# Low-rank tiles, split down-projections and a new order of gate products and routing in a four-stage recurrent and mixture-of-experts kernel

## The chip, the cores and the metric

One core of one Trainium2 chip. The metric is the device time of one launch in microseconds (us), measured on that core.

## The reference

Input x is (32, 128, 128): 32 sequences (b), 128 steps (s), 128 features (d). Four residual stages, all in float32:

```python
x = x + L0(x, cond, ...)   # gated recurrence along s
x = x + L1(x, cond, ...)   # experts
x = x + L2(x, fside, fside, cond[:, None, :], W, fc_bias)   # linear layer with a low-rank part per sequence
x = x + L3(x, cond, itok)  # mask times x
```

- L0: f = sigmoid(x W_f + b_f), i = sigmoid(x W_i + b_i), both divided by their sum; candidate = x W_h + b_h; products of f along s (a cumulative sum of logarithms), a weighted cumulative sum of i * candidate, and the initial hidden state decayed.
- L1: two shared experts, silu(x s_w1) * (x s_w3) s_w2, halved; eight routed experts gelu(x r_w1) r_w2, each times its gate. The gates are the two largest of eight sigmoid scores (with a bias in the choice), normalised to a sum of one, zero elsewhere. All of it is divided by 4.
- L2: gelu(x W + x v u^T / (128 * 16) + fc_bias + cond), with v = u = fside of its sequence, 128 x 16.
- L3: a 0/1 mask per sequence and feature, so the last residual is a gain of 1 or 2.

## The kernel before

Features lie on the 128 partitions. The 32 sequences are worked in GROUPS = 8 groups of GB = 4, so a group is a tile of 128 x N with N = 512 columns. One program per engine is written out by hand, with semaphores; each engine works strictly in the order written.

**The products (TensorE, L800 to L975).** For group g, `step(g)` (L917) issues:
1. `shared_up(g, 1)`, then `linear(g - 1)` (L907, the four products of the group before with its four effective weights w_eff, from x2 into bank LINEAR), then `shared_up(g, 2)` and `(g, 3)`. `shared_up(g, 0)` was issued in the step before.
2. `shared_down(g, 0)` and `(g, 1)` into the accumulator ACC.
3. For g >= 2 `route(g + 1)` (L874: the router scores in four column tiles of the array), then `gates_pre(g + 2)` (L822: the three gate products of L0, f32); for g = 1 the other way round.
4. `shared_down(g, 2)` and `(g, 3)`, `up(g, 0..4)`, then `expert_down(g, e)` (L901) for e = 0 to 7, with `up(g, e + 5)` behind each of the first three. Ahead of `expert_down(g, 6)` stand `lowrank(g + 1)` (L831, one product of v and u with 64 rows in use, u block-diagonal, the rest of the partitions zero) and `shared_up(g + 1, 0)`.

`shared_up` and `up` go through `split_product` (L802): x1 and the weights are each split into a high and a low part of type fp32r, and three passes (hi*hi L804, lo*hi L805, hi*lo L806) are accumulated. Down, gate, low-rank and linear products are plain f32, one call, two instructions.

**ScalarE (L239 to L370).** Per group g >= 1 with a next one: table of log and exp, `inverses(g + 1)` (L254: log_sum, inv_sum), silu table, `silus(g)` (L288; behind the second silu `output(g - 2)` L311 writes out_sb), `split_x1(g + 1)` (L284: x1_hi, a Copy), sigmoid table, `scores(g + 1)` (L275), `sigmoids(g + 2)` (L243), gelu table, eight `gelu(g, e)` (L298) with `linear(g - 1)` (L302, the gelu of L2) behind the second.

**GpSimd (L372 to L419).** new_info (L384), scaled (L390), x_decay (L397), x1_lo (L402), gate_sum (L409), one of each per group. Four memsets at the start clear v_in and u_in, and the low-rank loads wait for them (L214).

**VectorE (L421 to L798).** `start(g)` (L725): `effective(g)` (L583, w_eff from bank LOWRANK), `normalize(g + 1)` (L425: forget_norm, rate), `suffix_product(g + 1)` (L433, a scan), `residual2(g - 1)` (L576, x2 from ACC and x1), `shared(g, 0)` (L561), `decay_product(g + 1)`, `shared(g, 1)`, `scaled_sum(g + 1)`, `shared(g, 2)`, `residual1(g + 1)` (L468, x1), `shared(g, 3)`. Then `experts(g)` (L743): `turn_scores`, `top_first`, `one_first` of group g + 1, `candidates(g + 2)` (L473), and `expert(g, 0..7)` (L567, h_gated = gelu times gate) with the other small steps of the choice of experts of g + 1 between them. Group 1 has its own start, `second_start` (L702), and group 0 `first_step` (L671).

**SyncE (L183 to L236).** One DMA queue in the order written: per group g >= 2 `store(g - 2)` (waits for out_sb), `load_lowrank(g + 1)`, `spread_gates(g)` (L195: the gates go to DRAM and come back spread over 128 partitions in four transfers).

Of the kernel before, what the change touches and what calls it, by code (L numbers as in the profile page):

```python
# [4 lines left out]
B, S, D = 32, 128, 128  # L5
R = 16
# [9 lines left out]
SU = SHARED * 2  # L16
NH = 6
HALF = N // 2

WF, WI, WH = 0, 1, 2  # L20
W1, W3, WR = 0, SU, 2 * SU
# [15 lines left out]
def build(nc, xT, small_in, vT, uD, itok, gatesT, s1T, s3T, s2T, r1T, r2T, wlT, outT):  # L37
# [5 lines left out]
    with ExitStack() as ctx:  # L43
# [8 lines left out]
        w_hi = sb("w_hi", [128, UPS, 128], F32R)  # L52
        w_lo = sb("w_lo", [128, UPS, 128], F32R)
        w_down = sb("w_down", [128, SU + E, 128])
        w_lin = sb("w_lin", [128, 128])
        small = sb("small", [128, SMALL])
        router = small[:, ROUTER:ROUTER + 2 * TILE].rearrange("p (h e) -> p h e", h=2)
        cond = small[:, COND:COND + B]
# [54 lines left out]
        silu = [sb(f"silu{p}", [128, N]) for p in range(2)]  # L113
        h_shared = sb("h_shared", [128, SU, N])
        h_gated = [sb(f"h_gated{p}", [128, N]) for p in range(NH)]
        x2 = sb("x2", [128, N])

        v_in = [sb(f"v_in{p}", [128, 128]) for p in range(2)]
        u_in = [sb(f"u_in{p}", [128, N]) for p in range(2)]
        w_eff = [sb(f"w_eff{p}", [128, N]) for p in range(2)]  # L120
        x3 = sb("x3", [128, N])
        x2_gain = sb("x2_gain", [128, N])
        out_sb = sb("out_sb", [128, N])

        bank = [ctx.enter_context(nc.psum_tensor(f"bank{i}", [128, N], F32)) for i in range(8)]
        ACC, ROUTE, LINEAR = bank[5], bank[6], bank[7]

        LOWRANK = bank[0]
        PAIRS = ((bank[1], bank[2]), (bank[3], bank[4]), (bank[0], bank[1]), (bank[2], bank[3]))
        GATE_BANKS = (bank[4], bank[0], bank[1])  # L130
        UP = (bank[2], bank[3], bank[4], bank[0], bank[1], bank[2], bank[3], bank[4])

        LAST = (bank[7], bank[6], bank[0], bank[1])

        wg_loaded, small_loaded, consts_loaded = sem("wg_loaded"), sem("small_loaded"), sem("consts_loaded")
        tok_loaded = sem("tok_loaded")
# [26 lines left out]
        gate_step, gates_T_ready = sem("gate_step"), sem("gates_T_ready")  # L163
        shared_mm, silu_ready, h_shared_ready = sem("shared_mm"), sem("silu_ready"), sem("h_shared_ready")
        expert_mm, gelu_ready, h_gated_ready, down_mm = sem("expert_mm"), sem("gelu_ready"), sem("h_gated_ready"), sem("down_mm")
        x2_ready = sem("x2_ready")
        lowrank_mm, w_eff_ready, linear_mm = sem("lowrank_mm"), sem("w_eff_ready"), sem("linear_mm")
        act2_ready, x3_ready, out_ready = sem("act2_ready"), sem("x3_ready"), sem("out_ready")
# [14 lines left out]
        @block.sync  # L183
        def _(sp):
            def load_x(c):
                a, b = X_CHUNKS[c]
                sp.dma_start(x_all[:, a * N:b * N], xT[:, a * N:b * N]).then_inc(x_loaded[c], 16)

            def load_lowrank(g):
                if g >= 2:  # L190
                    sp.wait_ge(lowrank_mm, g - 1)
                sp.dma_start(v_in[g % 2][0:GB * R], vT[:, g * D:(g + 1) * D]).then_inc(v_loaded[g % 2], 16)
                sp.dma_start(u_in[g % 2][0:GB * R], uD[:, cols(g)]).then_inc(u_loaded[g % 2], 16)

            def spread_gates(g):  # L195
                sp.wait_ge(gates_T_ready, g + 1)
                sp.dma_start(gate_dram[g].rearrange("c (b t) -> b c t", b=GB), gate_T[:]).then_inc(gate_stored, 16)
                sp.wait_ge(gate_stored, 16 * (g + 1))
                if g >= 2:
                    sp.wait_ge(h_gated_ready, E * (g - 1))  # L200
                for q in range(E // 2):
                    pair = gate_dram[g, 2 * q:2 * q + 2].rearrange("e t -> (e t)")
                    sp.dma_start(gates[g % 2][:, 2 * q * N:2 * (q + 1) * N],
                                 pair.partition_broadcast(128)).then_inc(gates_loaded[g % 2][q], 16)

            def store(g):
                sp.wait_ge(out_ready, g + 1)
                sp.dma_start(outT[:, cols(g)], out_sb[:]).then_inc(out_stored, 16)

            load_x(0)  # L210
            load_x(1)
            sp.dma_start(w_raw[:, W1:W3, :], s1T).then_inc(s1_loaded, 16)
            sp.dma_start(w_raw[:, W3:WR, :], s3T).then_inc(s3_loaded, 16)
            sp.wait_ge(pool_ready, 3)  # L214
# [24 lines left out]
        def _(act):  # L239
# [58 lines left out]
            def gelu(g, e):  # L298
                act.wait_ge(expert_mm, E * g + e + 1)
                nc.scalar.activation(UP[e][:], UP[e][:], ACT.Gelu).then_inc(gelu_ready, 1)  # L300

            def linear(g):  # L302
                act.wait_ge(linear_mm, g + 1)
                if g == 0:
                    act.wait_ge(setup_step, SETUP_STEPS)
                for j in range(GB):
                    last = nc.scalar.activation(LINEAR[:, j * S:(j + 1) * S], LINEAR[:, j * S:(j + 1) * S], ACT.Gelu,
                                                bias=bias2[:, GB * g + j:GB * g + j + 1])
                last.then_inc(act2_ready, 1)
# [28 lines left out]
            for g in range(GROUPS):  # L338
# [10 lines left out]
                    split_x1(g + 1)  # L349
                if nxt:  # L350
                    load_table("sigmoid_and_others")
                    if g >= 1:
                        scores(g + 1)
                    if g + 2 < GROUPS:
                        sigmoids(g + 2)
                load_table("gelu_and_others")
                for e in range(E):
                    gelu(g, e)
                    if e == 1 and g >= 1:
                        linear(g - 1)  # L360
                if g == 0:
                    split_x1(1)
                    load_table("sigmoid_and_others")
                    scores(1)
# [8 lines left out]
        def _(pool):  # L373
            nc.gpsimd.memset(ones[:], 1.0).then_inc(pool_ready, 1)
            nc.gpsimd.memset(gate_cols[:], 0.0).then_inc(padding_ready, 1)
            for p in range(2):
                nc.gpsimd.memset(v_in[p][:], 0.0)
                last = nc.gpsimd.memset(u_in[p][:], 0.0)
                last.then_inc(pool_ready, 1)

            def new_infos(g):
                pool.wait_ge(inv_sum_ready, g + 1)
# [27 lines left out]

            pool.wait_ge(x1_lo_ready, 1)
            gate_total(1)
            for g in range(GROUPS - 1):
                new_infos(g + 1)
                scale(g + 1)
                add_x(g + 1)
                split_x1(g + 1)
                if g + 2 < GROUPS:
                    gate_total(g + 2)  # L419

        @block.vector  # L421
        def _(dve):
# [158 lines left out]
                    .then_inc(x2_ready, 1)  # L581

            def effective(g):  # L583
                dve.wait_ge(lowrank_mm, g + 1)
# [4 lines left out]
                nc.vector.scalar_tensor_tensor(seq(w_eff[g % 2]), seq(LOWRANK), 1.0 / (D * R),  # L589
                                               w_lin[:].unsqueeze(1).to_broadcast([128, GB, 128]), ALU.mult, ALU.add)\  # L590
                    .then_inc(w_eff_ready, 1)

            def residual3(g):
                dve.wait_ge(act2_ready, g + 1)
# [147 lines left out]

            def experts(g):  # L743
                nxt = g + 1 < GROUPS
                if nxt:
                    turn_scores(g + 1)
                    top_first(g + 1)
                    one_first(g + 1)
                if g + 2 < GROUPS:
                    candidates(g + 2)  # L750
                expert(g, 0)
                if nxt:
                    top_second(g + 1)
# [47 lines left out]
        def _(pe):  # L801
# [29 lines left out]
            def lowrank(g):  # L831
# [6 lines left out]
                nc.tensor.matmul(LOWRANK[:], v_in[g % 2][:], u_in[g % 2][:], start=True, stop=True)\  # L838
                    .then_inc(lowrank_mm, 1)

            def shared_up(g, s):
                if g == 0 and s == 0:
# [57 lines left out]

            def expert_down(g, e):  # L901
                k = E * g + e
                pe.wait_ge(h_gated_ready, k + 1)
                nc.tensor.matmul(ACC[:], w_down[:, SU + e, :], h_gated[k % NH][:], start=False, stop=(e == E - 1))\  # L904
                    .then_inc(down_mm, 1)
# [11 lines left out]
            def step(g):  # L917
# [5 lines left out]
                shared_up(g, 3)  # L923
                shared_down(g, 0)
                shared_down(g, 1)
                if g >= 2 and nxt:
                    route(g + 1)
                if g + 2 < GROUPS:
                    gates_pre(g + 2)
                if g == 1:  # L930
                    route(2)
                shared_down(g, 2)
                shared_down(g, 3)
                for e in range(5):
# [23 lines left out]
            pe.wait_ge(pool_ready, 3)  # L958
            keep_clock(4)
            pe.wait_ge(log_cum_ready, 1)  # L960
            keep_clock(10)
# [68 lines left out]
```

## Time and profile before

| | us |
|---|---|
| median of 3 runs | 238.08 |
| lowest, highest | 237.6, 239.1 |
| profiled execution, its own time | 238.1 |
| profiled execution, span from first to last instruction | 236.2 |
| busy TensorE, VectorE, ScalarE, GpSimd | 226.4, 182.8, 145.2, 46.0 |

Times in the rows are counted from the start of the span. Busy times of TensorE include modelled ends of pipelined products, so the distance from one start to the next tells more than a duration. A duration of VectorE or ScalarE has a tail of some hundredths in it, in which the next instruction has begun.

### The profile page before, as it was taken

The numbers are of one execution on the slowest core, as the hardware profiler recorded it, in microseconds if no ns is written. First come the engines' busy times: TensorE is split into PE (matmuls) and PEld (weight loads), VectorE is DVE, ScalarE is ACT, GpSimd is POOL, SyncE is SP. The second block draws the span as 40 slices with busy tenths as digits, with TensorE's granted clock in tenths as the row PEclk, the third lists the DMA queues.
The fourth block names the chain that finished last, engine by engine and source line by source line (L and its number), as shares of the span: only waits on it lengthen the run. The fifth ranks groups of instructions, "written<-read, shape, count | busy, mean of one in ns | idle before, by whom it ended". The sixth has DMA issues, their size and how long they took to land.

```text
span 236.2 us, 2814 instructions
## 1 busy us (share of the span) xinstructions
PE 226.4 (96%) x848; PEld 138.3 (59%) x848; DVE 182.8 (77%) x421; ACT 145.2 (61%) x244; POOL 46.0 (19%) x45
## 2 busy tenths in 40 slices
PE   8978999997999999999999999999999999999993
PEld 8475655464454756557465756557475756475652
DVE  3498998999988967979687968979677966842634
ACT  2685577852687467575777567575777468425731
POOL 2002043432210342024400342024401330000000
PEclk9999999999999999999999999999999999999999
DMA  6960057000190029001650038002640037002711
GB/s 199 352 228 3 1 136 258 0 1 0 53 316 1 0 92 344 5 0 58 176 205 4 0 108 332 0 3 66 215 160 0 0 137 288 16 0 111 301 47 46
DMA packets 10128, 25.17 MB, mean 107 GB/s; under 512 B 1408, under 2 KB 3456, under 8 KB 9984
## 3 DMA queue, kind: packets, MB, share of 16 engines
q1 hardware_dynamic: 9680, 24.71, 30.1%
q10 hardware_dynamic: 432, 0.27, 0.4%
q8 instruction: 7, 0.11, 0.2%
q14 instruction: 9, 0.07, 0.1%
HBM read 22.36 MB, written 2.62 MB: 106 GB/s over the span
## 4 chain that ended last, share of the span: by engine, by line
PE 61%; DVE 22%; DMA 6%; issue 5%; ACT 4%; SPq 1%; DVEq 0%; POOL 0%; ACTq 0%; POOLq 0%
PE bank L904 17%; PE bank L804 8%; PE bank L806 8%; PE bank L805 8%; PE bank L872 7%; PE bank L828 6%; DVE h_gated L574 4%; DMA gates<-gate_dram 4%; DMA gate_dram<-gate_T 2%; DVE h_shared L564 2%; PE bank L838 2%; PE bank L810 2%; PE bank L913 2%; DVE forget_norm L427 2%; ACT L241 1%
## 5 line engine op out<-in xcount | busy, mean ns | idle before, releaser
L804 PE MATMUL bank<-x_hi,w_hi 128*128 128x512 f32 x128 | 69.9, 546 | 1.4 <-DVE inp_cand L478 0.8
L904 PE MATMUL bank<-h_gated,w_down 128*128 128x512 f32 x128 | 62.8, 599 | 1.0 <-DVE h_gated L574 0.6
L574 DVE TENSOR_TENSOR h_gated<-bank,gates 128x512 f32<-128x512 f32 x64 | 42.7, 683 | 12.9 <-ACT bank L300 6.5
L300 ACT ACTIVATE bank<-bank 128x512 f32<-128x512 f32 x64 | 35.5, 592 | 27.9 <-PE bank L806 27.3
L806 PE MATMUL bank<-x_lo,w_hi 128*128 128x512 f32 x128 | 50.7, 396 | 0.0
L805 PE MATMUL bank<-x_hi,w_lo 128*128 128x512 f32 x128 | 50.6, 395 | 0.0
L241 ACT ACT_TABLE_LOAD x34 | 43.6, 1283 | 1.3 <-PEq L1022 0.7
L294 ACT ACTIVATE silu<-bank 128x512 f32<-128x512 f32 x32 | 19.1, 597 | 38.5 <-PE bank L806 33.4
L804 PEld LDWEIGHTS bank<-x_hi,w_hi 128*128 128x128 f32 x128 | 24.2, 189 | 17.5 <-issue 11.8
L904 PEld LDWEIGHTS bank<-h_gated,w_down 128*128 128x128 f32 x128 | 23.4, 189 | 18.8 <-issue 9.1
L805 PEld LDWEIGHTS bank<-x_hi,w_lo 128*128 128x128 f32 x128 | 24.2, 189 | 14.3 <-issue 11.0
L872 PE MATMUL bank<-h_shared,w_down 128*128 128x512 f32 x64 | 30.4, 597 | 0.6 <-DVE h_shared L564 0.6
L806 PEld LDWEIGHTS bank<-x_lo,w_hi 128*128 128x128 f32 x128 | 24.0, 188 | 5.8
L564 DVE SCALAR_TENSOR_TENSOR h_shared<-silu,bank 128x512 f32<-128x512 f32 x32 | 21.5, 671 | 3.5 <-ACT silu L294 3.4
L828 PE MATMUL bank<-x_all,w_gate 128*128 128x512 f32 x48 | 23.3, 619 | 0.1
L384 POOL TENSOR_TENSOR new_info<-inp_cand,inv_sum 128x512 f32<-128x512 f32 x7 | 9.8, 1406 | 68.6 <-ACT inv_sum L260 68.6
L872 PEld LDWEIGHTS bank<-h_shared,w_down 128*128 128x128 f32 x64 | 11.9, 189 | 12.6 <-issue 10.1
L828 PEld LDWEIGHTS bank<-x_all,w_gate 128*128 128x128 f32 x48 | 8.9, 198 | 10.3 <-issue 8.8
L409 POOL TENSOR_TENSOR gate_sum<-forget,inp 128x512 f32<-128x512 f32 x7 | 8.9, 1270 | 26.5 <-DVE x_lo L651 18.3
L452 DVE TENSOR_TENSOR_SCAN scaled_cum<-scan_mask,scaled 128x516 f32<-128x516 f32 x8 | 13.6, 1704 | 0.0
L402 POOL TENSOR_TENSOR x_lo<-x,x_hi 128x512 fp32r<-128x512 f32 x7 | 8.9, 1271 | 21.9 <-ACT x_hi L286 21.9
L810 PE MATMUL bank<-ones 128*128 128x128 f32 x70 | 10.8, 320 | 2.4 <-DVE log_cum L447 1.4
(102 smaller groups left out, 231.9 us busy)
## 6 DMA issues: line engine op xcount, KB each, us to landing
gates<-gate_dram SPq DMA_DIRECT2D x32, 512.0 KB, 5.7
out_T<-out_sb SPq DMA_DIRECT2D x7, 256.0 KB, 2.0
x_all<-in_xT SPq DMA_DIRECT2D x1, 1280.0 KB, 9.4
u_in<-in_uD SPq DMA_DIRECT2D x8, 128.0 KB, 3.1
x_all<-in_xT SPq DMA_DIRECT2D x3, 256.0 KB, 4.1
w_raw<-in_r1T SPq DMA_DIRECT2D x1, 512.0 KB, 5.5
w_down<-in_r2T SPq DMA_DIRECT2D x1, 512.0 KB, 7.0
gate_dram<-gate_T SPq DMA_DIRECT2D x8, 64.0 KB
```

Of the source, the lines that this page charges most:

```text
L241: nc.scalar.preload_act_table_set(name)
L294: nc.scalar.activation(silu[s % 2][:], PAIRS[s][0][:], ACT.Silu).then_inc(silu_ready, 1)
L300: nc.scalar.activation(UP[e][:], UP[e][:], ACT.Gelu).then_inc(gelu_ready, 1)
L564: nc.vector.scalar_tensor_tensor(h_shared[:, s, :], silu[s % 2][:], 1.0 / SHARED, PAIRS[s][1][:], ALU.mult, ALU.mult).then_inc(h_shared_re ...
L574: tt(h_gated[k % NH][:], UP[e][:], gates[g % 2][:, e * N:(e + 1) * N], ALU.mult).then_inc(h_gated_ready, 1)
L804: nc.tensor.matmul(out, w_hi[:, w, :], hi, start=True, stop=False)
L805: nc.tensor.matmul(out, w_lo[:, w, :], hi, start=False, stop=False)
L806: return nc.tensor.matmul(out, w_hi[:, w, :], lo, start=False, stop=True)
L810: nc.tensor.matmul(LINEAR[:, 0:128], ones[:], ones[:], start=True, stop=True)
L828: nc.tensor.matmul(GATE_BANKS[n][:], w_gate[:, n, :], x_all[:, cols(g)], start=True, stop=True)\
L872: nc.tensor.matmul(ACC[:], w_down[:, s, :], h_shared[:, s, :], start=(s == 0), stop=False)
L904: nc.tensor.matmul(ACC[:], w_down[:, SU + e, :], h_gated[k % NH][:], start=False, stop=(e == E - 1))\
```

## The change

**Down-projections.** For groups 1 to 6 the last two (LATE = 2) routed experts go through three f32r passes. Their weights are split once, in group 0: `down_hi` on ScalarE behind the sixth gelu, `down_lo` on GpSimd. Per group, ScalarE copies h_gated 6 and 7 to `gated_hi` behind the eight gelus, and GpSimd subtracts to get `gated_lo` behind gate_total. Each high copy waits for its h_gated and, from the second time on, for the products that read the buffer before; each product waits for its high and then its low part.

```diff
+            def gated_high(g, i):
+                act.wait_ge(h_gated_ready, E * (g + 1) - LATE + i + 1)
+                if g >= 2:
+                    act.wait_ge(down_mm, E * g - LATE + i + 1)
+                nc.scalar.activation(gated_hi[:, i, :], h_gated[(E * (g + 1) - LATE + i) % NH][:], ACT.Copy)\
+                    .then_inc(gated_hi_ready, 1)
...
                 for e in range(E):
                     gelu(g, e)
                     if e == 1 and g >= 1:
                         linear(g - 1)
+                    if e == 5 and g == 0:
+                        act.wait_ge(down_loaded, 32)
+                        nc.scalar.activation(down_hi[:], w_down[:, SU + E - LATE:], ACT.Copy).then_inc(down_split, 1)
+                if 1 <= g < GROUPS - 1:
+                    for i in range(LATE):
+                        gated_high(g, i)
...
+            def gated_low(g, i):
+                pool.wait_ge(gated_hi_ready, LATE * (g - 1) + i + 1)
+                nc.gpsimd.tensor_tensor(gated_lo[:, i, :], h_gated[(E * (g + 1) - LATE + i) % NH][:],
+                                        gated_hi[:, i, :].bitcast(F32), ALU.subtract).then_inc(gated_lo_ready, 1)
...
                 if g + 2 < GROUPS:
                     gate_total(g + 2)
+                if g == 0:
+                    pool.wait_ge(down_split, 1)
+                    nc.gpsimd.tensor_tensor(down_lo[:], w_down[:, SU + E - LATE:], down_hi[:].bitcast(F32), ALU.subtract)\
+                        .then_inc(down_split, 1)
+                else:
+                    for i in range(LATE):
+                        gated_low(g, i)
...
             def expert_down(g, e):
                 k = E * g + e
+                i = e - (E - LATE)
+                if i >= 0 and 1 <= g < GROUPS - 1:
+                    pe.wait_ge(down_split, 2)
+                    pe.wait_ge(gated_hi_ready, LATE * (g - 1) + i + 1)
+                    nc.tensor.matmul(ACC[:], down_hi[:, i, :], gated_hi[:, i, :], start=False, stop=False)
+                    nc.tensor.matmul(ACC[:], down_lo[:, i, :], gated_hi[:, i, :], start=False, stop=False)
+                    pe.wait_ge(gated_lo_ready, LATE * (g - 1) + i + 1)
+                    nc.tensor.matmul(ACC[:], down_hi[:, i, :], gated_lo[:, i, :], start=False, stop=(e == E - 1))\
+                        .then_inc(down_mm, 1)
+                    return
```

**Low-rank row tiles.** u is block-diagonal, so rows 0 to 31 touch only the first 256 columns and rows 32 to 63 only the last 256. The product becomes two, each in a row tile of its own (32 rows, 256 columns) and with a bank of its own: bank 0 and LINEAR, which now lie side by side as `two_banks`. w_lin is loaded twice as wide, and `effective` reads both banks in one instruction. From group 2 on the product also waits for x3 of two groups before, which reads LINEAR. The memsets of v_in and u_in go, with the two waits for them.

```diff
+                if g >= 2:
+                    pe.wait_ge(x3_ready, g - 1)
+                for h in range(2):
+                    rows = slice(h * ROWS, (h + 1) * ROWS)
+                    nc.tensor.matmul(two_banks[:, h, 0:PAIR], v_in[g % 2][rows, :], u_in[g % 2][rows, h * PAIR:(h + 1) * PAIR],
+                                     start=True, stop=True, tile_position=(h * ROWS, 0)).then_inc(lowrank_mm, 1)
```

**Order.** In groups 2 to 5 TensorE issues `gates_pre(g + 2)` ahead of `route(g + 1)`, as it did in group 1. ScalarE runs `sigmoids(g + 2)` ahead of `scores(g + 1)`, and VectorE `candidates(g + 2)` ahead of `turn_scores`, `top_first` and `one_first` of g + 1.

```diff
-                if g >= 2 and nxt:
-                    route(g + 1)
                 if g + 2 < GROUPS:
                     gates_pre(g + 2)
-                if g == 1:
-                    route(2)
+                if g >= 1 and nxt:
+                    route(g + 1)
```

## Rows read from the trace of the kernel before

**Rows 1.** The page: shares of the chain by engine, and TensorE's clock by slice
```profile
PE 61%; DVE 22%; DMA 6%; issue 5%; ACT 4%; SPq 1%; DVEq 0%; POOL 0%; ACTq 0%; POOLq 0%
PEclk9999999999999999999999999999999999999999
```

**Rows 2.** The chain of waits, 124 to 161 us: start, length, what
```profile
124.13 0.23 PE bank L805
...
128.73 0.86 PE bank L838 x2
...
134.11 0.89 PE bank L913 x8
...
139.52 0.36 PE bank L879 x8
139.88 2.77 PE bank L828 x6
...
160.51 0.89 PE bank L913 x8
```

**Rows 3.** Timeline, hand-over 3 to 4: start, length, engine, line, output<-inputs
```profile
126.79 1.28 ACT L241 ACT_TABLE_LOAD   x1
126.93 1.25 DVE L574 TENSOR_TENSOR h_gated<-bank,gates 128x512 f32<-128x512 f32 x2
...
128.84 0.63 ACT L260 ACTIVATE inv_sum<-log_sum 128x512 f32<-128x512 f32 x1
...
129.55 1.29 POOL L384 TENSOR_TENSOR new_info<-inp_cand,inv_sum 128x512 f32<-128x512 f32 x1 [11.84 <-ACT inv_sum L260]
129.63 0.69 DVE L589 SCALAR_TENSOR_TENSOR w_eff<-bank,w_lin 128x512 f32<-128x512 f32 x1 [1.44 <-PE bank L838]
...
130.24 1.16 DVE L427 TENSOR_TENSOR forget_norm<-forget,inv_sum 128x512 f32<-128x512 f32 x1
...
131.43 0.43 DVE L430 TENSOR_SCALAR rate<-forget_norm 128x512 f32<-128x512 f32 x1
...
133.04 0.67 DVE L580 SCALAR_TENSOR_TENSOR x<-bank,x 128x512 f32<-128x512 f32 x1
...
133.95 1.05 PE L913 MATMUL bank<-x,w_eff 128*128 128x128 f32 x8
```

**Rows 4.** Groups by line: the copy into fp32r on ScalarE (busy us, mean ns)
```profile
L286 ACT ACTIVATE x_hi<-x 128x512 fp32r<-128x512 f32 x7 | 4.4, 629 | 6.9 <-DVE x L471 6.9
```

**Rows 5.** One line's instructions, L427: min, median, max in ns
```profile
L427 DVE TENSOR_TENSOR forget_norm<-forget,inv_sum x8: 692/1156/1755, 11.4 to 183.0; 128x512 f32<-128x512 f32 x8
```

**Rows 6.** Timeline, group 0, GpSimd and VectorE
```profile
30.57 2.10 POOL L384 TENSOR_TENSOR new_info<-inp_cand,inv_sum 128x512 f32<-128x512 f32 x1 [8.71 <-ACT inv_sum L260]
...
31.47 1.75 DVE L427 TENSOR_TENSOR forget_norm<-forget,inv_sum 128x512 f32<-128x512 f32 x1
```

**Rows 7.** Timeline, hand-over 1 to 2
```profile
74.90 1.25 DVE L574 TENSOR_TENSOR h_gated<-bank,gates 128x512 f32<-128x512 f32 x2
...
81.15 1.05 PE L913 MATMUL bank<-x,w_eff 128*128 128x128 f32 x8
```

**Rows 8.** Timeline, group 6
```profile
187.42 1.27 ACT L316 ACTIVATE out_sb<-x,gain 128x128 f32<-128x128 f32 x4
...
195.67 1.07 ACT L300 ACTIVATE bank<-bank 128x512 f32<-128x512 f32 x2
...
197.43 0.69 DVE L574 TENSOR_TENSOR h_gated<-bank,gates 128x512 f32<-128x512 f32 x1 [1.39 <-DMA gates<-gate_dram]
```

**Rows 9.** Timeline of VectorE, group 4, ahead of its first expert
```profile
143.06 1.10 DVE L513 TENSOR_TENSOR one<-ranked,first 128x32 f32<-128x32 f32 x1
...
145.72 0.69 DVE L574 TENSOR_TENSOR h_gated<-bank,gates 128x512 f32<-128x512 f32 x1 [0.78 <-ACT bank L300]
```

**Rows 10.** Timeline of SyncE's queue at the start: the first low-rank load
```profile
2.60 0.57 SPq L192 DMA_DIRECT2D v_in<-in_vT  x1
```

**Rows 11.** Timeline of ScalarE, group 0: the seventh gelu
```profile
40.68 0.58 ACT L300 ACTIVATE bank<-bank 128x512 f32<-128x512 f32 x1 [0.98 <-PE bank L806]
```

More of the change, by code:

```diff
@@ L18 @@
 HALF = N // 2
+LATE = 2
 WF, WI, WH = 0, 1, 2
@@ L54, in build @@
         w_down = sb("w_down", [128, SU + E, 128])
-        w_lin = sb("w_lin", [128, 128])
+        down_hi = sb("down_hi", [128, LATE, 128], F32R)
+        down_lo = sb("down_lo", [128, LATE, 128], F32R)
+        w_lin = sb("w_lin", [128, 2 * S])
         small = sb("small", [128, SMALL])
@@ L115, in build @@
         h_gated = [sb(f"h_gated{p}", [128, N]) for p in range(NH)]
+        gated_hi = sb("gated_hi", [128, LATE, N], F32R)
+        gated_lo = sb("gated_lo", [128, LATE, N], F32R)
         x2 = sb("x2", [128, N])
-        v_in = [sb(f"v_in{p}", [128, 128]) for p in range(2)]
-        u_in = [sb(f"u_in{p}", [128, N]) for p in range(2)]
+        v_in = [sb(f"v_in{p}", [GB * R, 128]) for p in range(2)]
+        u_in = [sb(f"u_in{p}", [GB * R, N]) for p in range(2)]
         w_eff = [sb(f"w_eff{p}", [128, N]) for p in range(2)]
@@ L123, in build @@
         out_sb = sb("out_sb", [128, N])
-        bank = [ctx.enter_context(nc.psum_tensor(f"bank{i}", [128, N], F32)) for i in range(8)]
-        ACC, ROUTE, LINEAR = bank[5], bank[6], bank[7]
-        LOWRANK = bank[0]
+        two_banks = ctx.enter_context(nc.psum_tensor("two_banks", [128, 2, N], F32))
+        bank = [two_banks[:, 0, :]] + [ctx.enter_context(nc.psum_tensor(f"bank{i}", [128, N], F32)) for i in range(1, 7)]
+        ACC, ROUTE, LINEAR = bank[5], bank[6], two_banks[:, 1, :]
+        ROWS, PAIR = 2 * R, 2 * S
         PAIRS = ((bank[1], bank[2]), (bank[3], bank[4]), (bank[0], bank[1]), (bank[2], bank[3]))
@@ L131, in build @@
         UP = (bank[2], bank[3], bank[4], bank[0], bank[1], bank[2], bank[3], bank[4])
-        LAST = (bank[7], bank[6], bank[0], bank[1])
+        LAST = (LINEAR, bank[6], bank[0], bank[1])
         wg_loaded, small_loaded, consts_loaded = sem("wg_loaded"), sem("small_loaded"), sem("consts_loaded")
@@ L165, in build @@
         expert_mm, gelu_ready, h_gated_ready, down_mm = sem("expert_mm"), sem("gelu_ready"), sem("h_gated_ready"), sem("down_mm")
+        down_split, gated_hi_ready, gated_lo_ready = sem("down_split"), sem("gated_hi_ready"), sem("gated_lo_ready")
         x2_ready = sem("x2_ready")
@@ L190, in load_lowrank @@
                 if g >= 2:
-                    sp.wait_ge(lowrank_mm, g - 1)
-                sp.dma_start(v_in[g % 2][0:GB * R], vT[:, g * D:(g + 1) * D]).then_inc(v_loaded[g % 2], 16)
-                sp.dma_start(u_in[g % 2][0:GB * R], uD[:, cols(g)]).then_inc(u_loaded[g % 2], 16)
+                    sp.wait_ge(lowrank_mm, 2 * g - 2)
+                sp.dma_start(v_in[g % 2][:], vT[:, g * D:(g + 1) * D]).then_inc(v_loaded[g % 2], 16)
+                sp.dma_start(u_in[g % 2][:], uD[:, cols(g)]).then_inc(u_loaded[g % 2], 16)
             def spread_gates(g):
@@ L351, in _ @@
                     load_table("sigmoid_and_others")
+                    if g + 2 < GROUPS:
+                        sigmoids(g + 2)
                     if g >= 1:
                         scores(g + 1)
-                    if g + 2 < GROUPS:
-                        sigmoids(g + 2)
                 load_table("gelu_and_others")
@@ L375, in _ @@
             nc.gpsimd.memset(gate_cols[:], 0.0).then_inc(padding_ready, 1)
[L376 to L379, printed above, removed]
             def new_infos(g):
@@ L583, in effective @@
             def effective(g):
-                dve.wait_ge(lowrank_mm, g + 1)
+                dve.wait_ge(lowrank_mm, 2 * g + 2)
                 if g == 0:
@@ L588, in effective @@
                     dve.wait_ge(linear_mm, g - 1)
-                nc.vector.scalar_tensor_tensor(seq(w_eff[g % 2]), seq(LOWRANK), 1.0 / (D * R),
-                                               w_lin[:].unsqueeze(1).to_broadcast([128, GB, 128]), ALU.mult, ALU.add)\
-                    .then_inc(w_eff_ready, 1)
+                nc.vector.scalar_tensor_tensor(w_eff[g % 2][:].rearrange("p (h c) -> p h c", h=2), two_banks[:, :, 0:PAIR],
+                                               1.0 / (D * R), w_lin[:].unsqueeze(1).to_broadcast([128, 2, PAIR]),
+                                               ALU.mult, ALU.add).then_inc(w_eff_ready, 1)
             def residual3(g):
@@ L744, in experts @@
                 nxt = g + 1 < GROUPS
+                if g + 2 < GROUPS:
+                    candidates(g + 2)
                 if nxt:
@@ L748, in experts @@
                     one_first(g + 1)
-                if g + 2 < GROUPS:
-                    candidates(g + 2)
                 expert(g, 0)
@@ L837, in lowrank @@
                     pe.wait_ge(h_gated_ready, E * (g - 1) + 4)
-                nc.tensor.matmul(LOWRANK[:], v_in[g % 2][:], u_in[g % 2][:], start=True, stop=True)\
-                    .then_inc(lowrank_mm, 1)
+                if g >= 2:
[4 more added lines that the diff above has]
+                                     start=True, stop=True, tile_position=(h * ROWS, 0)).then_inc(lowrank_mm, 1)
             def shared_up(g, s):
@@ L957, in _ @@
             gates_pre(1)
-            pe.wait_ge(pool_ready, 3)
             keep_clock(4)
@@ L1019 @@
         "r2T": lay(L1_cond_r_w2, 2, 0, 1),
-        "wlT": lay(L2_cond_W, 1, 0),
+        "wlT": np.concatenate([lay(L2_cond_W, 1, 0)] * 2, 1),
     }
```

1 line of the change is left out of this document (removed).

## The prediction

> **What bounds the kernel now.** I read the page's shares first, then the chain of waits in order of time, then the timelines of ScalarE, GpSimd and VectorE around the point where one group hands over to the next. TensorE holds most of the chain at full clock [rows 1], and over the steady groups nearly all of it: the pieces stand back to back, and the linear products (L913) return after 160.51 - 134.11 = 26.4 us [rows 2]. So the first reading is "TensorE-bound, every tenth taken from it counts". The second reading decides this forecast: how little air the other engines have. At the hand-over from group 3 to 4 the linear products start at 133.95 in the timeline [rows 3]. What they multiply (x2, L580) is written from 133.04 on, about 0.62 long, so ready near 133.66: 0.3 of air. Behind x2 stands a chain on three engines [rows 3]: after its last gelu ScalarE loads the log and exp table at 126.79 and ends inv_sum at 128.84 + 0.63 = 129.47; GpSimd starts new_info at 129.55; VectorE, which has w_eff until 130.24, then does forget_norm, rate, suffix and x2 in that order. Five hand-overs carry this chain, from 1 to 2 up to 5 to 6; the last, 6 to 7, has no inv_sum.
>
> **Part 1, TensorE's saving.** An f32 product of 512 columns is 0.86 us in two instructions, an f32r pass 0.23 [rows 2], so three passes 0.70. Twelve products (experts 6 and 7 of groups 1 to 6) save 0.16 each, 0.31 a group, 1.9 in all, where nothing else is late for TensorE.
>
> **Part 2, the two copies on ScalarE.** gated_high stands behind the last gelu and ahead of the next table load, and waits for h_gated 6 and 7, which VectorE makes from 126.93 to 128.18 [rows 3]. A copy of this shape into fp32r takes 0.63 with its tail [rows 4], 0.60 from start to start. The first runs beside the second h_gated, to 128.25; the second ends at 128.87. Only then comes the table. From table to inv_sum's end are 129.47 - 126.79 = 2.68, so inv_sum ends at 131.55 in place of 129.47, and its readers start at 131.63, 2.08 later. Queued behind the copies is silu 0 too, whose reader stands behind x2 anyway.
>
> **Part 3, what VectorE makes of it.** Before, w_eff hid half of new_info, and forget_norm still took 1.16 [rows 3] against 0.69 at its shortest [rows 5]: new_info ends at 129.55 + 1.29 = 130.84, forget_norm at 131.40, so it was held until GpSimd was done. Now both are released together. In group 0 they met like this, and GpSimd's new_info (2.10 long, so held itself until about 31.5) went ahead of forget_norm, which took 1.75 [rows 6]. From GpSimd's start I add 1.29 (new_info), 0.56 (130.84 to 131.40), 0.03, then 1.61 for rate and suffix (131.43 to 133.04) and 0.62 for x2: 4.1. So x2 is there at 131.63 + 4.1 = 135.7 and the linear products start at 135.8 in place of 133.95. Forget_norm first, then new_info, then the rest has the same sum. A hand-over of this kind costs 1.87, and TensorE's 0.31 of this stretch is swallowed by its own wait. The hand-overs 2-3, 3-4 and 4-5 have these times: 5.6.
> From 1 to 2 it is worse: h_gated 6 and 7 run from 74.90 to 76.15 [rows 7], later against TensorE. The second copy ends at 76.85, the readers start at 76.85 + 2.76 = 79.6, x2 is there at 83.7, the products start at 83.8 in place of 81.15: 2.65.
> From 5 to 6 some comes back. In group 6 VectorE waited 1.39 for the gates from DRAM and began at 197.43 [rows 8]. Their transfer stands in SyncE's queue behind the store of out_sb (187.42), which follows silu 1, and that needs the shared product ahead of the linear ones: not delayed. Gelu 0 (195.67 + 0.58) moves by about 2.05 to 198.3, VectorE starts at 198.35: 0.9 later instead of 1.87.
> From 6 to 7 nothing waits for the log table: TensorE saves its 0.31.
>
> **Part 4, the subtractions on GpSimd.** Twelve, each about the 1.29 of new_info. A pair runs from 128.3 to 130.9, ahead of the new start of new_info. TensorE wants the low parts at 131.3 and 132: no wait. VectorE has only w_eff there; were it held too, it would end by 131.5, still ahead of 131.63. 0.
>
> **Part 5, low-rank tiles.** The product takes 0.86 [rows 2]. Two tiles side by side, each with half the columns, would take 0.43; with no overlap and a price for changing the tiling, over 0.86. The nearest rows are the four column tiles of the routing: 0.36, and 2.77 for the gate products behind them, which by 3 x 0.86 should be 2.58. Four tiles of 128 columns fully side by side would be 0.22, so 0.36 + 0.19 - 0.22 = 0.33 is lost around them. I take 0.43 + 0.33 = 0.76, a saving of 0.10, with bounds +0.43 and -0.33. It counts only where TensorE does not wait at the next linear products anyway, the last hand-over: 0.1. Its new wait for x3 is met long before.
> By the Trainium skill (TensorEngine Tiling (Array Packing), Tiling Modes, Key Properties) a change of tiling mode drains the engine, while tiles of one mode run in parallel; its Theoretical Speedup allows 2x at a contraction of 64 or less. The 0.33 around the routing tiles agrees with the drain; by the 2x alone the forecast would be 0.3 lower.
>
> **Part 6, gate products ahead of the routing** (groups 2 to 5). They start where the routing stood, at 139.5, and the routing follows 2.8 later, near 142.3, scores near 143.1 after the two sigmoids. VectorE does its candidates, then the transpose, then six steps of some 0.22; GpSimd's gate_sum holds one of them, as it held L513 to 1.10 [rows 9]. That ends near 145.2, and expert 0 starts at 145.72 [rows 9] by gelu 0, which doesn't move. The cover is 0.5 less 0.2 (VectorE moves by 2.06, TensorE by 1.87): I cost it at 0; if it is gone, each of four groups pays 0.4 to 0.9, the most that gate_sum holds.
>
> **Part 7, the rest.** Memsets and a wait go from the start, where the low-rank load was issued at 2.60 with no wait shown ahead of it [rows 10]: 0. w_lin is 64 KB larger: 0. down_hi falls into an idle 0.98 between gelus of group 0 [rows 11], down_lo ahead of VectorE steps that wait for new_info anyway: 0; without that cover 0.4 once.
>
> **Sum.** 2.65 + 5.6 + 0.9 - 0.31 - 0.1 = +8.7. The profiled execution took 238.1 us, 1.9 more than its span of 236.2; the median of the runs is 238.08, the same. Forecast 246.8 us, 3.7% slower. Within 1% (235.7 to 240.5) is about what a measurement can't tell from no change.
>
> **Rivals.**
> (a) VectorE keeps its turn: forget_norm, rate, suffix and x2 in a row while GpSimd waits. For it: both are released within 0.1 us. Against it: rows 6, where GpSimd got in between. From 131.63: 0.61 + 0.03 + 1.61 + 0.62 = 2.87, products at 134.6, 0.65 a hand-over; 1.4 from 1 to 2, nothing from 5 to 6: 1.4 + 1.95 - 0.4 = +2.95, 241.0.
> (b) Faster: x2 isn't late, because ScalarE's chain has more air than I read, and TensorE stays the bound. It turns on whether x2 is ready when the shared product ahead of linear ends. Price: -1.9 and seven low-rank products at -0.1 to -0.43: 233.2 to 235.5, say 235. For it: TensorE's share of the chain. Against it: 0.3 of air for 2.08 of delay.
> (c) Part 6's cover is gone: +1.6 to 3.6 on top, 248.4 to 250.4. For it: the cover is thin.
> (d) The granted clock falls in the new waits of 2 us. It read full in all forty slices [rows 1]. Above 250.
>
> **Chances.** The forecast's own case (244 to 248) 0.58, (a) and mixtures up to 244 0.14, (c) 0.10, (d) 0.04, (b) 0.10, near no change 0.04. Faster 0.10, same 0.06, slower 0.84. The range 240.3 to 250 leaves out (b), (d) and most of the last.
>
> **What would show it.** In the profile after: TensorE idle by 1.8 to 2.7 us ahead of the linear products in five hand-overs, released by VectorE's x2; forget_norm starting right behind inv_sum, no longer behind w_eff; two Copy instructions between last gelu and table; 0.70 for a down product of three passes; no wait for gates in group 6. The forecast is wrong if linear stands back to back with the shared product ahead of it, or if TensorE's new idle time stands before a down product.

## The result and the profile after

The changed kernel takes 250.69 us (median of 6), the kernel before 237.94 in the same runs: a ratio of 1.056, interval 1.052 to 1.059. The forecast was 246.8, its range ended at 250.0. The direction is as forecast and so is the place; 3.9 us more were lost than forecast, and the time lies outside the range.

Three lines of the page after: TensorE's clock by slice, the shares of the chain, and the group of the linear products (L953, before L913). The clock, full in every slice before [rows 1], has three dents; VectorE's and ScalarE's shares of the chain have grown; and 10.3 us of idle time ahead of the linear products, ended by x2, are new:

```profile
PEclk9999999999999799999999989999999979999999
...
PE 44%; DVE 34%; ACT 11%; issue 10%; DVEq 1%; POOL 0%; ACTq 0%; POOLq 0%
...
L953 PE MATMUL two_banks<-x,w_eff 128*128 128x128 f32 x56 | 8.8, 305 | 10.3 <-DVE x L606 10.3
```

The timeline after at the hand-over 3 to 4, which answers to [rows 3] (L305 the last gelu, L311 the new copies, L429 the subtractions, L453 forget_norm, L456 rate, L606 x2):

```profile
131.64 0.58 ACT L305 ACTIVATE bank<-bank 128x512 f32<-128x512 f32 x1 [0.97 <-PE bank L832]
132.44 1.25 DVE L600 TENSOR_TENSOR h_gated<-bank,gates 128x512 f32<-128x512 f32 x2
133.12 1.23 ACT L311 ACTIVATE gated_hi<-h_gated 128x512 fp32r<-128x512 f32 x2 [0.90 <-DVE h_gated L600]
133.83 2.53 POOL L429 TENSOR_TENSOR gated_lo<-h_gated,gated_hi 128x512 fp32r<-128x512 f32 x2 [10.84 <-ACT gated_hi L311]
134.37 1.28 ACT L246 ACT_TABLE_LOAD   x1
...
136.41 0.63 ACT L265 ACTIVATE inv_sum<-log_sum 128x512 f32<-128x512 f32 x1
137.08 0.69 DVE L453 TENSOR_TENSOR forget_norm<-forget,inv_sum 128x512 f32<-128x512 f32 x1 [1.50 <-ACT inv_sum L265]
137.12 1.80 POOL L398 TENSOR_TENSOR new_info<-inp_cand,inv_sum 128x512 f32<-128x512 f32 x1 [0.77 <-ACT inv_sum L265]
137.81 1.41 DVE L456 TENSOR_SCALAR rate<-forget_norm 128x512 f32<-128x512 f32 x1
139.25 1.23 DVE L462 TENSOR_TENSOR_SCAN suffix<-rate,pad_one 128x516 f32<-128x516 f32 x1
140.40 0.67 DVE L606 SCALAR_TENSOR_TENSOR x<-bank,x 128x512 f32<-128x512 f32 x1
141.12 1.43 PE L953 MATMUL two_banks<-x,w_eff 128*128 128x128 f32 x8 [1.92 <-DVE x L606]
```

This is the chain of the forecast, link by link. Before, the table load began 0.14 ahead of the h_gated pair, right behind the last gelu; now it begins at 134.37, 0.7 behind the pair's end, and everything after it follows. Two things stand in between: ScalarE's last gelu ends near 132.22, then it sits 0.90 waiting for the first h_gated (the number in brackets on the L311 row), then come 1.25 us of copies. Forget_norm went first this time (0.69), new_info was held until it was done (1.80 for 1.29), and rate was held in turn (1.41 for 0.43): VectorE and GpSimd one after the other. That is the second of the two orders of part 3, with the same sum: from 137.08 to x2's start 140.40 and 0.62 on are 3.94 (forecast 4.1).

Now the linear products of all hand-overs, and TensorE's clock behind four of them. First the timeline rows, then the windows (length, busy us of TensorE, of its weight loads, of VectorE, ScalarE and GpSimd, then the granted clock, DMA share, GB/s):

```profile
50.50 1.16 PE L953 MATMUL two_banks<-x,w_eff 128*128 128x128 f32 x8
83.10 1.44 PE L953 MATMUL two_banks<-x,w_eff 128*128 128x128 f32 x8 [2.61 <-DVE x L606]
112.88 1.16 PE L953 MATMUL two_banks<-x,w_eff 128*128 128x128 f32 x8 [1.91 <-DVE x L606]
...
170.91 1.16 PE L953 MATMUL two_banks<-x,w_eff 128*128 128x128 f32 x8 [1.91 <-DVE x L606]
...
199.14 1.42 PE L953 MATMUL two_banks<-x,w_eff 128*128 128x128 f32 x8 [1.91 <-DVE x L606]
...
224.27 1.05 PE L953 MATMUL two_banks<-x,w_eff 128*128 128x128 f32 x8
```

```profile
84.00:86.00 2.00, 2.00 (x7) 1.66 (x7) 2.00 (x3) 0.00 (x0) 0.90 (x1) 0.50 0.45 125
112.00:114.00 2.00, 1.12 (x9) 1.12 (x10) 1.97 (x5) 0.77 (x3) 1.18 (x1) 1.00 0.18 69
...
143.00:145.00 2.00, 2.00 (x6) 1.52 (x6) 2.00 (x3) 0.00 (x0) 1.18 (x1) 0.50 0.40 103
...
201.00:203.00 2.00, 2.00 (x6) 1.52 (x6) 2.00 (x3) 0.00 (x0) 1.19 (x1) 0.50 0.40 106
```

| from one linear product to the next | before | after | difference | forecast |
|---|---|---|---|---|
| 0-1 to 1-2 | 29.97 | 32.60 | +2.63 | +2.65 |
| 1-2 to 2-3 | 26.38 | 29.78 | +3.40 | +1.87 |
| 2-3 to 3-4 | 26.42 | 28.24 | +1.82 | +1.87 |
| 3-4 to 4-5 | 26.40 | 29.79 | +3.39 | +1.87 |
| 4-5 to 5-6 | 26.38 | 28.23 | +1.85 | +1.87 |
| 5-6 to 6-7 | 24.57 | 25.13 | +0.56 | -1.38 |

The last row's forecast is the 0.97 given back in group 6, 0.31 and 0.10. Three of the six are 1.5 us and more above it, and they are those with a linear row of 1.42 to 1.44 in front. Behind these rows the clock is 0.50, which is the lower level of 1.2 GHz: TensorE goes from the linear to the shared down-products (timeline, L902) in 88.46 - 83.10 = 5.36 us there, and in 116.68 - 112.88 = 3.80 at the full clock, 2.4 GHz:

```profile
88.46 1.88 PE L902 MATMUL bank<-h_shared,w_down 128*128 128x512 f32 x4
...
116.68 1.88 PE L902 MATMUL bank<-h_shared,w_down 128*128 128x512 f32 x4
```

Such a fall costs 1.56 us, three of them 4.7. It repeats: the mean granted clock of all six timed executions is 0.976 to 0.979, and it is 0.977 in the profiled one with its three falls. Start and end of the kernel are 0.7 and 0.4 shorter. The start varies so between the profiles of all the kernels here (first linear product at 49.97 to 51.25); the end is shorter by 0.3 to 0.4 in every kernel with the tiles and the new order.

### The profile page after: what moved, and what is told of

It is laid out like the page before. It is cut to its first block, busy times and chain, and to the rows that moved or that the text cites. A ratio compares the mean times of both kernels' runs of the same rounds, so it can differ in the third digit from the quotient of the medians.

```text
span 248.8 us, 2921 instructions
## 1 busy us (share of the span) xinstructions
PE 228.7 (92%) x876; PEld 142.7 (57%) x876; DVE 182.0 (73%) x421; ACT 153.1 (62%) x257; POOL 63.1 (25%) x54
## 4 chain that ended last, share of the span: by engine, by line
PE 44%; DVE 34%; ACT 11%; issue 10%; DVEq 1%; POOL 0%; ACTq 0%; POOLq 0%
PE bank L902 9%; DVE h_gated L600 9%; PE bank L944 5%; PE bank L830 5%; PE bank L832 4%; PE bank L831 4%; ACT L246 4%; PE bank L854 4%; PE two_banks L953 3%; DVE rate L456 3%; DVE forget_norm L453 3%; DVE h_shared L590 2%; PE two_banks L836 2%; ACT log_sum L261 2%; PE two_banks L854 2%
## 5 line engine op out<-in xcount | busy, mean ns | idle before, releaser
L830 PE MATMUL bank<-x_hi,w_hi 128*128 128x512 f32 x112 | 59.6, 533 | 1.5 <-DVE inp_cand L504 0.9
L944 PE MATMUL bank<-h_gated,w_down 128*128 128x512 f32 x104 | 51.4, 599 | 1.4 <-DVE h_gated L600 1.2
L305 ACT ACTIVATE bank<-bank 128x512 f32<-128x512 f32 x56 | 32.7, 590 | 27.1 <-PE bank L832 26.3
L600 DVE TENSOR_TENSOR h_gated<-bank,gates 128x512 f32<-128x512 f32 x56 | 37.3, 683 | 12.4 <-ACT bank L305 7.1
L832 PE MATMUL bank<-x_lo,w_hi 128*128 128x512 f32 x112 | 45.1, 403 | 0.0
L831 PE MATMUL bank<-x_hi,w_lo 128*128 128x512 f32 x112 | 44.9, 401 | 0.0
L429 POOL TENSOR_TENSOR gated_lo<-h_gated,gated_hi 128x512 fp32r<-128x512 f32 x12 | 15.2, 1283 | 67.0 <-ACT gated_hi L311 67.0
L902 PE MATMUL bank<-h_shared,w_down 128*128 128x512 f32 x64 | 30.8, 603 | 0.6 <-DVE h_shared L590 0.6
L299 ACT ACTIVATE silu<-bank 128x512 f32<-128x512 f32 x24 | 14.2, 597 | 16.4 <-PE bank L832 13.8
L953 PE MATMUL two_banks<-x,w_eff 128*128 128x128 f32 x56 | 8.8, 305 | 10.3 <-DVE x L606 10.3
L902 PEld LDWEIGHTS bank<-h_shared,w_down 128*128 128x128 f32 x64 | 11.5, 189 | 11.5 <-issue 9.1
L854 PE MATMUL bank<-x_all,w_gate 128*128 128x512 f32 x32 | 16.5, 599 | 0.1
L504 DVE SCALAR_TENSOR_TENSOR inp_cand<-bank,small,inp 128x512 f32<-128x512 f32 x8 | 6.0, 747 | 12.8 <-PE bank L854 11.4
```

The source lines that it names most:

```text
L299: nc.scalar.activation(silu[s % 2][:], PAIRS[s][0][:], ACT.Silu).then_inc(silu_ready, 1)
L600: tt(h_gated[k % NH][:], UP[e][:], gates[g % 2][:, e * N:(e + 1) * N], ALU.mult).then_inc(h_gated_ready, 1)
L830: nc.tensor.matmul(out, w_hi[:, w, :], hi, start=True, stop=False)
L831: nc.tensor.matmul(out, w_lo[:, w, :], hi, start=False, stop=False)
L832: return nc.tensor.matmul(out, w_hi[:, w, :], lo, start=False, stop=True)
L854: nc.tensor.matmul(GATE_BANKS[n][:], w_gate[:, n, :], x_all[:, cols(g)], start=True, stop=True)\
```

## The experiments

**Fill the wait.** If the clock is the missing term, keeping TensorE at work in the wait gives it back. keep_clock(8) is eight products of 128 columns of ones into LINEAR, which the linear products then write over.

```diff
                 shared_up(g, 1)
+                if 2 <= g < GROUPS - 1:
+                    pe.wait_ge(w_eff_ready, g + 1)
+                    pe.wait_ge(x3_ready, g - 1)
+                    keep_clock(8)
                 if g >= 1:
                     linear(g - 1)
```

> The changed kernel with eight filler products (128 columns of ones, about 0.24 us each) ahead of the linear products in the hand-overs 1-2 to 5-6, in the wait for x2; the result does not change. Theory (the excess over the forecast is TensorE's clock, at 1.2 GHz for some 3.4 us behind three of the five waits, 1.55 us each): the granted clock reads full throughout, linear products return after 28.2 us every time instead of 29.8 and 28.2 in turn, time 250.7 - 4.6 = 246.1. Rival (the alternation comes from the waits or transfers themselves, the clock is only its sign): the 29.8 stay, 250 to 251. Rival (fillers get in the way of the linear products): above 251.

Measured 246.06 us, ratio 1.037 (1.035 to 1.039). The clock by slice and three linear products of this kernel:

```profile
PEclk9997999999999999999999999999999999999999
...
111.85 1.16 PE L953 MATMUL two_banks<-x,w_eff 128*128 128x128 f32 x8
140.08 1.16 PE L953 MATMUL two_banks<-x,w_eff 128*128 128x128 f32 x8
168.31 1.16 PE L953 MATMUL two_banks<-x,w_eff 128*128 128x128 f32 x8
```

28.23 us each time: the alternation is gone and the 1.82 remain. The edit changes nothing but what TensorE does in the wait, so the clock is the cause of the rest and not a sign of it. The expectation missed in one point: the clock did not read full throughout. It was low from 21 to 24 us, in group 0, where nothing was filled; TensorE had waited 0.48 and 0.88 us there before, and the changed kernel with waits of 0.48 and 0.89 at the same place kept its clock. The three other timed executions have a mean clock of 0.999, the profiled one 0.993, and they are 0.3 to 0.8 us shorter.

**Half of the filling.** The same edit with keep_clock(4).

> As the run with eight filler products, but with four, some 0.95 us of the wait. Theory (the clock falls for idle time in the wait; in the run with copies only it fell behind a wait of 2.28 and not behind four of 1.6): waits of 1.7 and four of 1.0 are left, the clock stays, 28.2 us each time, 246.1. Rival (work of short columns doesn't keep it): one to three falls, 247.6 to 250.7.

Measured 246.12 us, ratio 1.034 (1.031 to 1.037). Waits of 1.73 and four of 1.0 are left, and the page shows no fall:

```profile
PEclk9999999999999999999999999999999999999999
...
83.53 1.16 PE L953 MATMUL two_banks<-x,w_eff 128*128 128x128 f32 x8 [1.73 <-DVE x L606]
111.72 1.16 PE L953 MATMUL two_banks<-x,w_eff 128*128 128x128 f32 x8 [1.00 <-DVE x L606]
```

Filler work of some 0.95 us in each wait was enough in this execution. One of the four timed ones has a mean clock of 0.993, which one fall gives, and is the longest (246.96); where that fall lies isn't known.

**Undo the split.** Copies, subtractions and three-pass products out, tiles and order kept.

```diff
-                if 1 <= g < GROUPS - 1:
-                    for i in range(LATE):
-                        gated_high(g, i)
...
-                else:
-                    for i in range(LATE):
-                        gated_low(g, i)
...
-                if i >= 0 and 1 <= g < GROUPS - 1:
+                if False:
```

> The changed kernel with the f32r down-projections undone (no copies on ScalarE, no subtractions on GpSimd, plain f32 products), low-rank tiles and the new order kept. Theory: all of the loss comes from the split's copies; no wait ahead of the linear products, 26.3 us from one to the next, 237.5 to 238.2. Rival (the new order of gates and routing costs, too): 239 to 241. Rival (the row tiles save the 0.23 a product that they are shorter): 236.3.

Measured 237.04 us, ratio 0.998 (0.996 to 1.000), just below the 237.5 to 238.2 expected; the kernel before takes 237.32 beside it. The linear products (L940 here) wait for nothing and return after 26.36 to 26.38 us:

```profile
107.63 1.05 PE L940 MATMUL two_banks<-x,w_eff 128*128 128x128 f32 x8
...
133.99 1.05 PE L940 MATMUL two_banks<-x,w_eff 128*128 128x128 f32 x8
```

The whole loss is in the split. Tiles and order together bring 0.03 us in each of the four steady stretches, 0.30 from 5-6 to 6-7 and 0.3 at the end, and they lose 0.40 from 0-1 to 1-2 (81.27 - 50.90 = 30.37 against 29.97). In group 1 ScalarE and VectorE have the new order too, and VectorE now waits 1.36 us there for the sigmoids ahead of its candidates; that this makes the 0.40 was not tried. The 0.30 goes with the wait for the gates of group 6, which is 1.06 here and was 1.39 before.

**The copies alone.** gated_high stays and nothing reads what it writes; no subtraction, plain f32 down-products. VectorE waits for the copy before it writes over its source.

```diff
                 if k >= NH:
                     dve.wait_ge(down_mm, k - NH + 1)
+                    og, oe = divmod(k - NH, E)
+                    if oe >= E - LATE and 1 <= og < GROUPS - 1:
+                        dve.wait_ge(gated_hi_ready, LATE * (og - 1) + oe - (E - LATE) + 1)
```

> The changed kernel with the two copies on ScalarE kept but read by no one (plus a wait of VectorE before it writes over what a copy reads): no subtractions on GpSimd, plain f32 down products. Theory (the copies' place ahead of the log table makes the whole delay, the saved 0.31 of TensorE is lost in its own wait): waits of about 1.6 us ahead of the linear products (1.9 less the 0.31 that TensorE now spends), hand-overs as in the changed kernel, 249 to 251.5; with waits shorter by 0.3 the clock may fall less often, and then 246 to 249. Rival (GpSimd's subtractions make the delay through the read port it shares or by holding new_info): 238 to 241.

Measured 248.19 us, ratio 1.046 (1.044 to 1.048), in the second range that the theory allowed. The timeline (L946 is linear here, L599 x2):

```profile
82.67 2.05 PE L946 MATMUL two_banks<-x,w_eff 128*128 128x128 f32 x8 [2.28 <-DVE x L599]
112.48 1.16 PE L946 MATMUL two_banks<-x,w_eff 128*128 128x128 f32 x8 [1.59 <-DVE x L599]
140.70 1.16 PE L946 MATMUL two_banks<-x,w_eff 128*128 128x128 f32 x8 [1.59 <-DVE x L599]
168.91 1.16 PE L946 MATMUL two_banks<-x,w_eff 128*128 128x128 f32 x8 [1.58 <-DVE x L599]
```

The waits are the changed kernel's less 0.32, the products come at the same distance of 28.2. So GpSimd's subtractions cost nothing at this place, the three-pass products gain nothing at the hand-over, and the two copies on ScalarE, with their wait for h_gated, are enough for the whole delay. The clock fell once in the profiled execution (247.38 us), behind the wait of 2.28, and not behind four of 1.58 to 1.59; without that fall it would be near 246, an estimate from 247.38 - 1.56. The other executions are 0.5 to 1.3 us longer, at a mean clock of 0.990 to 0.991 against 0.993; whether they had a second fall isn't shown.

**x2 ahead in VectorE's order.**

```diff
                 effective(g)
+                residual2(g - 1)
                 if nxt:
                     normalize(g + 1)
                     suffix_product(g + 1)
-                residual2(g - 1)
                 shared(g, 0)
```

> The changed kernel with x2 ahead of forget_norm, rate and suffix in VectorE's start(g). Theory (x2 is late only because it is queued behind the chain from inv_sum): no wait ahead of linear in hand-overs 2-3 to 5-6; VectorE's and ScalarE's chain to the gelus comes some 1.5 us late instead, and the wait moves to the down products: 27 to 27.8 us a group, 241 to 246. Rival (x2 waits for the low parts or for TensorE): waits ahead of linear as before, 250.

Measured 246.06 us, ratio 1.037 (1.032 to 1.042), just above the expected 241 to 246. Two of the four executions have a mean clock of 0.993 and take 246.74 and 247.13, the two at 1.000 take 244.47 and 245.37. The wait moved: linear stands back to back again, and the time is lost to late h_gated and h_shared, at 27.84 us a group. The first line below is a sum of waits (us in all, times, longest); in the kernel before the same wait is 6.5 us in 10 times.

```profile
PEld bank L944 <- DVE h_gated L600: 13.6, 20, 1.2
...
136.92 1.05 PE L953 MATMUL two_banks<-x,w_eff 128*128 128x128 f32 x8
...
139.91 0.50 PE L830 MATMUL bank<-x_hi,w_hi 128*128 128x512 f32 x1 [0.53 <-DVE h_shared L590]
```

So the delay is not in x2's place in VectorE's order: with the copies behind the last gelu, the chain through ScalarE and VectorE sets the pace, and this order only shows it elsewhere.

**The copies behind inv_sum**, the subtractions behind new_info.

```diff
                     inverses(g + 1)
+                if g >= 2:
+                    for i in range(LATE):
+                        gated_high(g - 1, i)
                 load_table("silu_and_others")
...
                 new_infos(g + 1)
+                if g >= 2:
+                    for i in range(LATE):
+                        gated_low(g - 1, i)
                 scale(g + 1)
```

> The changed kernel with the copies behind inv_sum (ahead of the silu table) and the subtractions behind new_info. Theory (GpSimd and VectorE hold each other up whenever VectorE has two inputs from SBUF or a tensor_scalar): inv_sum is back at its old time, but two subtractions of 1.27 fall among forget_norm, rate and suffix, and the second low part is ready near 134.4 in the old times, so the linear products start some 2 us late all the same, 247 to 251. Rival (only ScalarE's order matters): the wait ahead of linear is 0 to 0.7, 236.5 to 240.

Measured 246.75 us, ratio 1.036 (1.033 to 1.039), just below the 247 to 251 that was expected and far above the rival's 236.5 to 240. At its hand-over 3 to 4:

```profile
132.26 1.14 ACT L311 ACTIVATE gated_hi<-h_gated 128x512 fp32r<-128x512 f32 x2
132.32 0.69 DVE L617 SCALAR_TENSOR_TENSOR w_eff<-two_banks,w_lin 128x512 f32<-128x512 f32 x1 [1.20 <-PE two_banks L870]
132.43 1.30 POOL L398 TENSOR_TENSOR new_info<-inp_cand,inv_sum 128x512 f32<-128x512 f32 x1 [11.99 <-ACT inv_sum L265]
132.93 1.35 DVE L455 TENSOR_TENSOR forget_norm<-forget,inv_sum 128x512 f32<-128x512 f32 x1
133.69 3.14 POOL L429 TENSOR_TENSOR gated_lo<-h_gated,gated_hi 128x512 fp32r<-128x512 f32 x2
134.31 1.37 DVE L458 TENSOR_SCALAR rate<-forget_norm 128x512 f32<-128x512 f32 x1
135.45 0.50 PE L942 MATMUL bank<-gated_lo,down_hi 128*128 128x512 f32 x1 [1.14 <-POOL gated_lo L429]
135.72 2.19 DVE L464 TENSOR_TENSOR_SCAN suffix<-rate,pad_one 128x516 f32<-128x516 f32 x1
136.88 0.50 PE L942 MATMUL bank<-gated_lo,down_hi 128*128 128x512 f32 x1 [0.46 <-POOL gated_lo L429]
```

Two subtractions of 1.27 are spread over 3.14, forget_norm, rate and suffix take 4.9 us where undisturbed ones take 2.3 (0.69, 0.43, 1.23 less tails), and TensorE now waits for the low parts. The linear products return after 28.21 and 28.22 us (82.19, 110.40, 138.62), as in the changed kernel where the clock holds. So moving the copies alone doesn't free the kernel: the subtractions, which cost nothing in the place before, keep TensorE waiting 1.14 + 0.46 = 1.60 us in this one. The Trainium skill (SBUF — State Buffer, Who interferes with whom) says that a GpSimd instruction that reads SBUF and a VectorE one with two SBUF inputs, or in a two-port mode, exclude each other, and that the order of issue decides who waits. The held forget_norm, rate and suffix agree, and w_eff, which has one of its inputs in PSUM and ran beside new_info in this kernel, kept its 0.69.

**Experts 2 and 3 in place of 6 and 7.** The copies go where ScalarE waited for TensorE, between gelus; TensorE issues `up(g, 7)` ahead of down 2, and low-rank and first shared product behind down 3.

```diff
                 for e in range(E):
                     gelu(g, e)
...
+                    if e in (4, 5) and 1 <= g < GROUPS - 1:
+                        gated_high(g, e - 4)
...
-                    if e == 6 and nxt:
+                    if e == (4 if early else 6) and nxt:
                         lowrank(g + 1)
                         shared_up(g + 1, 0)
+                    if early and e == 2:
+                        up(g, 7)
```

> The changed kernel with experts 2 and 3 split instead of 6 and 7: the high copies stand on ScalarE behind the fifth and the sixth gelu, where it waits 0.6 and 0.98 for TensorE, and nothing stands between the last gelu and the log table. TensorE issues the up product of expert 7 ahead of down 2, and the low-rank and first shared product behind down 3. Theory (the loss is the place of the copies, not the split): no wait ahead of linear, 26.4 - 0.31 = 26.1 us from one to the next, 235 to 236.3, faster than before. Rival (GpSimd's subtractions now meet VectorE's small steps with two inputs from SBUF and make the h_gated late, 1.3 us each): waits ahead of down products, 237.5 to 241.

Measured 236.15 us (median of 6), ratio 0.992 (0.990 to 0.995): 0.8% faster than the kernel before, a small gain, but its interval excludes 1. The changed kernel, which splits as many products, stood at 1.056. In its timeline:

```profile
81.60 1.05 PE L953 MATMUL two_banks<-x,w_eff 128*128 128x128 f32 x8
...
107.64 1.05 PE L953 MATMUL two_banks<-x,w_eff 128*128 128x128 f32 x8
...
122.72 0.63 ACT L312 ACTIVATE gated_hi<-h_gated 128x512 fp32r<-128x512 f32 x1 [0.16 <-DVE h_gated L600]
...
123.99 0.63 ACT L312 ACTIVATE gated_hi<-h_gated 128x512 fp32r<-128x512 f32 x1
...
124.94 1.07 DVE L570 TENSOR_SCALAR fallback<-valid 128x4 f32<-128x4 f32 x1
...
133.67 1.05 PE L953 MATMUL two_banks<-x,w_eff 128*128 128x128 f32 x8
```

26.03 to 26.05 us a group where before it was 26.38 to 26.42 and without the split 26.36 to 26.38. The 0.33 between the last two is the 0.31 that part 1 forecast for the three-pass products, if the new places of the low-rank and up products cost and bring nothing. A small step of VectorE is held for 1.07 by a subtraction, in a stretch with room for it. Not in group 1: from 50.96 to 81.60 are 30.64, 0.67 more than before. Of this 0.40 are lost without the split too; VectorE's first expert waits 0.58 for gates there (0.31 before), and TensorE once 0.28 for a low part. How the rest divides was not tried.

## Why the prediction missed

- **The step that failed is the granted clock, which the sum put at nothing and rival (d) at 0.04.** The reason given was the forty full slices before; a fall got no price of its own, only "above 250", which is where the time came out. Those slices had no wait of this size ahead of the linear products; the forecast itself added five. Measured are three falls of 1.56, 4.7 us. With the waits filled the kernel takes 1.034 to 1.037 times the time before, 8.1 to 8.7 us, where the forecast said 8.7.
- **The account of the two profiles**: the span grew by 12.6 us. The six stretches of the table give 13.65, of which 4.7 are falls and 9.0 the rest (forecast 8.75); start and end give back 1.05, which the forecast didn't have. So that the filled kernel comes so near to 8.7 is in part chance.
- **Parts 1 to 3 held.** A copy 0.63 long and a pair of them ending 0.65 behind the h_gated pair, inv_sum late by two copies, forget_norm and new_info one after the other, waits of 1.9 and 2.6 released by x2. +1.82 and +1.85 for the undisturbed hand-overs against +1.87. That the first gave +2.63 against +2.65 is in part luck: VectorE's last pair stood 0.2 later behind the linear products than taken, and the chain behind inv_sum was 0.2 shorter (3.9 for 4.1). The three passes take 0.70, and their gain is lost in the wait, as the run with the copies alone shows (waits 0.32 shorter, same distance). Rival (a), VectorE keeping its turn through to x2, is out: rate was held. Rival (c) is out, too: without the split the steady stretches don't lengthen.
- **Part 4 held**, and by the same run: without the subtractions nothing is gained. The pair ends at 136.36, ahead of new_info at 137.12.
- **Part 5 brought less than its 0.10.** The low-rank product is 0.63 from its start to the next instead of 0.86, but most of the 0.23 goes around the tiles: from the six down products ahead of it to the second pass behind it are 129.66 - 125.99 = 3.67 before and 129.71 - 126.08 = 3.63 without the split. That is 0.04 a group.
- **Parts 6 and 7 held in their sum**: tiles, new order and the missing memsets together are 0.998 of the time before. Part 6 looked at groups 2 to 5 only and said nothing of group 1, where 0.40 are lost; gains of 0.3 in group 6 and 0.3 at the end make up for it.
- **Group 6 gave back less.** Without the fall its row is 0.56 - 1.56 = -1.0, forecast -1.38. Its first h_gated does wait for a gelu and no longer for gates. With half the filling it comes 9.80 behind the linear products instead of 10.70, which is 0.90 for the 0.97 forecast. TensorE's stretch shortens by less: by 0.69 without the three passes (the run with the copies alone, 23.88 for 24.57, tiles and order included) and by 1.02 with them (half the filling, 23.55).
- **Rival (b)**, a faster kernel, would have needed air on ScalarE that wasn't there behind the last gelu. There was air between the gelus, as experts 2 and 3 show.

## What to carry to other kernels

An instruction on an engine with 60% of busy time cost its full length, and the wait for its own input on top, where it stood between the last gelu and a table load at the head of the next chain; look for the idle gaps of that engine by time, and move the work into one. When a forecast adds waits to TensorE, price the clock as a term, at two levels, even if the old profile never shows the lower one; a few short products in the wait were a cheap test here, and gave back 4.6 us (250.7 to 246.1). And subtract from any gain on the bounding engine what it will wait for next: 0.31 a group came to nothing behind the last gelu and to 0.33 between the gelus.

## What was not expected of the hardware

- The clock fell behind waits of 2.61 and 2.28 and behind two of 1.91 to 1.92, and not behind two others of 1.91 in the same execution, nor behind 1.58 to 1.59 four times or 1.73. With the copies behind inv_sum it fell once behind waits of 1.14 and 0.46, with x2 ahead once behind 1.83, and in group 0 of the filled kernel once behind 0.48 and 0.88. So the length of the wait alone doesn't decide. What does wasn't settled, and with it whether a given wait costs its own length or 1.6 us more. The number of falls of the changed kernel repeated in all its executions all the same.
- A fall in full work costs 1.56 us although TensorE had stood idle only 1.9: the low level goes on well into the work behind the wait (passes start at 84.76, 85.19 and 85.61, 0.43 apart instead of 0.23).
